# VectorE's order in a gated-attention and expert kernel: routing moved behind the residual, two small operations dropped, loops written out

## The edit

On VectorE the routing of s - 2 (one-hots, sum, reciprocal) moves behind the residual of s - 1; log_sigmoid moves ahead of log_norms; the row numbers (row_ids) and places move behind second_shift. The difference of the two logits is no longer an operation: ScalarE's exponential takes the second logit as bias and the first with scale -1, one activation per tile of tokens, behind the maximum. The reciprocal writes the probability straight into the rows, so its copy is gone. ScalarE does sigmoid and decays ahead of copy_xn and normed_rows. All loops are written out in Python, with the tiny operations behind their waits gone, and in the expert part each scatter waits for its own tile.

```diff
-        def steps(eng, step, count):
-            for s in range(-2, 2):
+        def steps(step, count):
+            for s in range(-2, count + 2):
                 step(s, s % 2, 1 - s % 2)
-            with eng.Fori(0, (count - 4) // 2, 1) as i:
-                step(i * 2 + 2, 0, 1)
-                step(i * 2 + 3, 1, 0)
-            for s in range(count - 2, count + 2):
-                step(s, s % 2, 1 - s % 2)
...
-                    if not isinstance(q, int):
-                        hold_pool(b)
...
-                if isinstance(e, int):
-                    pool.wait_ge(S["y_out"], e * ST + j + 1)
-                elif j in (0, 2):
-                    pool.wait_ge(S["y_out"], e * ST + (2 if j == 0 else ST))
-                if j in (0, 2):
-                    if since(e, 2):
-                        pool.wait_ge(S["held"], (e - 2) * 2 + j // 2 + 1)
-                    hold_pool(2 + b * 2 + j // 2).then_inc(S["held"], 1)
+                pool.wait_ge(S["y_out"], e * ST + j + 1)
...
             def exp_gap(q):
-                act.wait_ge(S["gap_ready"], q + 1)
-                nc.scalar.activation(e_gap[:, :], gap[:, :], ACT.Exp).then_inc(S["egap"], 1)
+                act.wait_ge(S["top"], q * 2 + 1)
+                for t in range(TT):
+                    nc.scalar.activation(e_gap[:, t:t + 1], top[:, t, 0:1], ACT.Exp, bias=top[:, t, 1:2],
+                                         scale=-1.0).then_inc(S["egap"], 1)
...
                 if within(s + 1, SEQS):
                     norm_kv(s + 1)
+                    sigmoid(s + 1)
+                    decays(s + 1, o)
                 if within(s + 2, SEQS):
                     copy_xn(s + 2, b)
                 if within(s - 1, SEQS):
                     normed_rows(s - 1, o, 0)
-                if within(s + 1, SEQS):
-                    sigmoid(s + 1)
-                    decays(s + 1, o)
...
-            def logit_gap(q):
-                nc.vector.tensor_tensor(gap[:, :], top[:, :, 1], top[:, :, 0], ALU.subtract).then_inc(S["gap_ready"], 1)
...
-            def chance(q):
+            def chance(q, b):
                 dve.wait_ge(S["p_chain"], q * 2 + 1)
-                nc.vector.reciprocal(p_one[:, :], e_sum[:, :]).then_inc(S["p_chain"], 1)
+                nc.vector.reciprocal(rows[:, b, :, 0, C], e_sum[:, :]).then_inc(S["p_chain"], 1)
...
-                dve.wait_ge(S["p_chain"], q * 2 + 2)
-                nc.vector.tensor_copy(rows[:, b, :, 0, C], p_one[:, :]).then_inc(S["rows_ready"], 1)
+
+            def row_ids(q, b):
                 for c in range(TOP_K):
                     nc.vector.tensor_copy(rows[:, b, :, c, C + 1].bitcast(i32),
                                           pair_ids[:, c, bass.ds(q * TT, TT)]).then_inc(S["rows_ready"], 1)
...
                     key_value(s, b, 2)
-                if within(s - 2, SEQS):
-                    logit_gap(s - 2)
-                    one_hot(s - 2)
                 if within(s - 1, SEQS):
                     gate_o(s - 1, o)
-                if within(s - 2, SEQS):
-                    sum_of_two(s - 2)
-                    add_hot(s - 2)
                 if within(s, SEQS):
                     scan(s, b, 2)
-                if within(s - 2, SEQS):
-                    chance(s - 2)
-                if within(s, SEQS):
                     key_value(s, b, 3)
                 if within(s - 1, SEQS):
                     residual(s - 1, o)
+                if within(s - 2, SEQS):
+                    one_hot(s - 2)
+                    sum_of_two(s - 2)
+                    add_hot(s - 2)
+                    chance(s - 2, b)
                 if within(s, SEQS):
                     scan(s, b, 3)
...
                 if within(s - 1, SEQS):
                     second_mean(s - 1)
                 if within(s + 1, SEQS):
+                    log_sigmoid(s + 1)
+                if within(s + 1, SEQS):
                     log_norms(s + 1)
-                if within(s - 2, SEQS):
-                    places(s - 2, b)
                 if within(s - 1, SEQS):
                     second_shift(s - 1)
-                if within(s + 1, SEQS):
-                    log_sigmoid(s + 1)
+                if within(s - 2, SEQS):
+                    row_ids(s - 2, b)
+                    places(s - 2, b)
+                if within(s + 1, SEQS):
                     norm_k(s + 1, o)
```

More of the change, by code:

```diff
@@ L60, in preln_gla_moe @@
         spare = sb("spare", [P, T])
-        hold_v = sb("hold_v", [P, 1])
-        hold_p = sb("hold_p", [P, 6])
         eps_rms = sb("eps_rms", [P, 1])
@@ L115, in preln_gla_moe @@
         end = sb("end", [P, TOP_K])
-        gap, e_gap, e_sum, p_one = (sb(n, [P, TT]) for n in ("gap", "e_gap", "e_sum", "p_one"))
+        e_gap, e_sum = sb("e_gap", [P, TT]), sb("e_sum", [P, TT])
         hot = sb("hot", [P, TT, 3, EXPERTS], bf16)
@@ L160, in preln_gla_moe @@
             "osq_ready den_ps r_o rsilu_ready y_ready x1_ps x1_ready ln2_stats ln2 shift_ready xn2_ready "
-            "x2T_ps x2T_ready lg_ps top hot_ready hots_ready base_ready gap_ready egap pos_ps pos_read route p_chain "
+            "x2T_ps x2T_ready lg_ps top hot_ready hots_ready base_ready egap pos_ps pos_read route p_chain "
             "seen_ready rows_ready slot_ready sent "
-            "xe0 xe1 w1_0 w1_1 w2_0 w2_1 xeT_ps xhi_ready xlo_ready w1hi_ready w1lo_ready h_ps relu_done hsq_done ye_ps y_out landed_even landed_odd held tagged cleared pair0 pair1 pair2 pair3 first_sum total stored"
+            "xe0 xe1 w1_0 w1_1 w2_0 w2_1 xeT_ps xhi_ready xlo_ready w1hi_ready w1lo_ready h_ps relu_done hsq_done ye_ps y_out landed_even landed_odd tagged cleared pair0 pair1 pair2 pair3 first_sum total stored"
         ).split():
@@ L168, in preln_gla_moe @@
         xe_in, w1_in, w2_in = [S["xe0"], S["xe1"]], [S["w1_0"], S["w1_1"]], [S["w2_0"], S["w2_1"]]
-        def steps(eng, step, count):
-            for s in range(-2, 2):
-                step(s, s % 2, 1 - s % 2)
-            with eng.Fori(0, (count - 4) // 2, 1) as i:
-                step(i * 2 + 2, 0, 1)
-                step(i * 2 + 3, 1, 0)
-            for s in range(count - 2, count + 2):
+        def steps(step, count):
+            for s in range(-2, count + 2):
                 step(s, s % 2, 1 - s % 2)
         def within(n, count):
-            return not isinstance(n, int) or 0 <= n < count
+            return 0 <= n < count
         def since(n, k):
-            return not isinstance(n, int) or n >= k
+            return n >= k
         def landed_before(e, b):
-            return (e - b) // 2 * (ST * 16) if isinstance(e, int) else (e - b) * (ST * 8)
+            return (e - b) // 2 * (ST * 16)
         def arrived(e, b):
[L197 to L204, removed]
+            return (e - b) // 2 * 16 + 16
         block = ctx.enter_context(nc.Block())
@@ L248, in _ @@
                 load(s, s, 1 - s)
[L249 to L252, removed]
+            for s in range(2, EXPERTS - 1):
+                load(s, s % 2, 1 - s % 2)
             for b in range(2):
@@ L343, in step @@
                     dispatch(s - 2, b, 1, 1)
-                if isinstance(s, int) and s == 1:
+                if s == 1:
                     pool.wait_ge(S["filled"], EXPERTS * 16)
-            steps(pool, step, SEQS)
+            steps(step, SEQS)
             pool.wait_ge(S["cleared"], -(-CLEAR // (ST * C)) * 16)
             def scatter(e, b, j):
-                if isinstance(e, int):
-                    pool.wait_ge(S["y_out"], e * ST + j + 1)
-                elif j in (0, 2):
-                    pool.wait_ge(S["y_out"], e * ST + (2 if j == 0 else ST))
-                if j in (0, 2):
-                    if since(e, 2):
-                        pool.wait_ge(S["held"], (e - 2) * 2 + j // 2 + 1)
-                    hold_pool(2 + b * 2 + j // 2).then_inc(S["held"], 1)
+                pool.wait_ge(S["y_out"], e * ST + j + 1)
                 nc.gpsimd.indirect_dma_start(
@@ L368, in step @@
                         scatter(s, b, j)
-            steps(pool, step, EXPERTS)
+            steps(step, EXPERTS)
         @block.scalar
@@ L390, in norm_x @@
             def norm_x(q):
-                if isinstance(q, int):
-                    act.wait_ge(S["ln1_shift"], (q + 1) * TT)
+                act.wait_ge(S["ln1_shift"], (q + 1) * TT)
                 if since(q, 1):
@@ L507, in normed_rows @@
                 for t in range(TT):
-                    nc.scalar.activation(rows[:, b, t, c, 0:C], x1[:, bass.ds(q * TT + t, 1), :].rearrange("p n c -> p (n c)"), ACT.Identity, bias=ln2_shift[:, t:t + 1],
+                    nc.scalar.activation(rows[:, b, t, c, 0:C], x1[:, q * TT + t, :], ACT.Identity, bias=ln2_shift[:, t:t + 1],
                                          scale=ln2_rstd[:, t:t + 1]).then_inc(S["xn2_ready"], 1)
@@ L559, in step @@
                     copy_q(s + 2, b)
-                if isinstance(s, int) and s < 1:
+                if s < 1:
```

(37 more changed lines are left out.)

## The computation

```python
# attention: x is (8, 256, 128); 16 heads of 8
xn = layernorm(x)
q, k, v = (rmsnorm(xn @ W) for W in (Wq, Wk, Wv))
gt = log_sigmoid(xn @ Wgt) / 16.0
# per head: S_t = exp(g_t) * S_{t-1} + k_t^T v_t ;  o_t = q_t @ S_t
x = x + (silu(xn @ Wg) * rmsnorm(o)) @ Wo
# experts
xf = layernorm(x)
top_logits, top_idx = top_k(xf @ w_g.T, 2)
router_probs = softmax(top_logits)          # of two logits
rank = place of the token in its expert, first choices before second ones
valid = rank < capacity                     # 640
buf[expert, rank] = xf                      # rows of each expert
out = x + sum(prob * (relu(buf @ c_fc) ** 2) @ c_proj)
```

## The kernel as it stood

| | us |
|---|---|
| median of 3 runs | 243.12 |
| range | 243.06 to 244.19 |
| the profiled execution, its own time | 243.79 |
| its span in the trace | 242.1 |

### One profiled run, no edit

The page is one execution under the profiler, slowest core; times in us unless marked ns, Lnnn a source line. Parts: engine busy times, 40 slices in busy tenths (PEclk is TensorE's granted clock), DMA queues, the critical chain, the costliest instruction groups (busy, mean ns, idle before and its releaser), DMA issues.

```text
span 242.1 us, 4262 instructions
## 1 busy us (share of the span) xinstructions
PE 187.8 (78%) x1167; PEld 160.7 (66%) x1167; DVE 174.6 (72%) x554; ACT 116.0 (48%) x289; POOL 130.5 (54%) x149
## 2 busy tenths in 40 slices
PE   6679999968789887878834874999999999997000
PEld 4367878755666665557632763999999999997000
DVE  3799899989999999999933402666866865854035
ACT  4678787586565857554054102536436426421000
POOL 7016545468494875858573450046846755778500
PEclk9979999999999999995895696799999999999955
DMA  3999930000000000000000113315514524211087
GB/s 99 269 235 186 283 124 0 0 27 22 12 22 11 33 11 22 22 4 33 11 33 22 37 44 110 98 28 159 173 37 160 164 51 163 61 46 39 29 272 248
DMA packets 25393, 20.59 MB, mean 85 GB/s; under 512 B 2304, under 2 KB 21520, under 8 KB 25376
## 3 DMA queue, kind: packets, MB, share of 16 engines
q1 hardware_dynamic: 23072, 16.15, 25.4%
q0 software_dynamic: 2304, 4.24, 5.2%
HBM read 10.34 MB, written 10.56 MB: 86 GB/s over the span
## 4 chain that ended last, share of the span: by engine, by line
DVE 25%; PE 22%; issue 21%; DMA 14%; POOL 7%; ACT 4%; SPq 2%; DVEq 1%; POOLq 1%; ACTq 0%
PE wide L1132 7%; PE bank L1144 7%; DMA xe<-slots 7%; DVE state L702 6%; POOL pairs L360 3%; DVE wide L691 3%; DVE gap L751 3%; DMA pair_in<-pairs 3%; POOL slots L323 2%; DMA slots<-rows,slot 2%; PE bank L1119 2%; DMA xall<-L_attn_x 2%; PE wide L1029 2%; PE bank L978 1%; DVE x L714 1%
## 5 line engine op out<-in xcount | busy, mean ns | idle before, releaser
L302 POOL TENSOR_TENSOR qs<-state,qT 128x512 f32<-128x512 f32 x32 | 41.0, 1281 | 33.2 <-DVE state L702 33.0
L360 POOL DMA_INDIRECT pairs<-y,tags x40 | 43.2, 1079 | 12.4 <-issue 11.3
L323 POOL DMA_INDIRECT slots<-rows,slot x32 | 31.8, 993 | 19.0 <-issue 8.0
L702 DVE TENSOR_TENSOR_SCAN state<-decay,wide 128x512 f32<-128x512 f32 x32 | 38.6, 1207 | 0.3 <-ACT decay L428 0.2
L1144 PE MATMUL bank<-w,h 128*128 128x128 f32 x320 | 37.1, 275 | 1.7 <-issue 1.7
L1144 PEld LDWEIGHTS bank<-w,h 128*128 128x128 f32 x320 | 36.6, 192 | 1.9 <-issue 1.9
L1016 PE MATMUL wide<-qs,pick 128*128 128x256 f32 x128 | 34.3, 400 | 2.0 <-POOL qs L302 1.5
L878 DVE TENSOR_TENSOR h<-h_relu 128x640 f32<-128x640 f32 x32 | 26.3, 821 | 5.7 <-ACT h_relu L585 5.3
L1016 PEld LDWEIGHTS wide<-qs,pick 128*128 128x128 f32 x128 | 22.8, 194 | 8.8 <-POOL qs L302 5.5
L585 ACT ACTIVATE h_relu<-wide 128x640 f32<-128x640 f32 x32 | 22.1, 706 | 12.2 <-PE wide L1132 9.0
L895 DVE TENSOR_SCALAR y<-bank,tags 128x128 f32<-128x128 f32 x40 | 13.4, 348 | 19.0 <-PE bank L1144 19.0
(11 more groups left out here) (140 smaller groups left out, 399.6 us busy)
## 6 DMA issues: line engine op xcount, KB each, us to landing
slots<-empty_rows SPq DMA_DIRECT2D x8, 325.0 KB, 9.6
xe<-slots SPq DMA_DIRECT2D x8, 325.0 KB, 3.2
w<-L_ffn_c_fc SPq DMA_DIRECT2D x8, 256.0 KB, 3.6
w<-L_ffn_c_proj SPq DMA_DIRECT2D x8, 256.0 KB, 3.7
pair_in<-pairs SPq DMA_DIRECT2D x4, 512.0 KB, 5.6
pairs<-zero_rows SPq DMA_DIRECT2D x6, 320.0 KB, 8.0
out<-x SPq DMA_DIRECT2D x4, 256.0 KB, 2.5
pairs<-y,tags POOLq DMA_INDIRECT x40
```

Of the source, the lines that this page charges most:

```text
L302: nc.gpsimd.tensor_tensor(qs[:, j % 2, :].rearrange("p (e t) -> p e t", e=2), state[:, j % 2, :].rearrange("p (e t) -> p e t", e=2), qT[:, ...
L323: nc.gpsimd.indirect_dma_start(out=slots, out_offset=bass.IndirectOffsetOnAxis(ap=slot[:, b, t, c:c + 1].bitcast(u32), axis=0), in_=rows[: ...
L360: nc.gpsimd.indirect_dma_start(out=pairs, out_offset=bass.IndirectOffsetOnAxis(ap=tags[:, b, j, 1:2].bitcast(u32), axis=0), in_=y[:, b, j, ...
L702: nc.vector.tensor_tensor_scan(state[:, j % 2, :], decay[:, b, :], VE[j % 2], 0.0, ALU.mult, ALU.add).then_inc(S["scan_done"], 1)
```

## Forecast, written ahead of the run

The prediction took VectorE, almost without a pause, to bound the attention part and TensorE the experts. From 243.1 us it took 4.5 (six steps), 0.8 (scatters) and 0.5 (loops): 237.3 us, between 233.3 and 241.0.

## On the chip

New time over old: 1.0074, so slower.

| | before | changed |
|---|---|---|
| median, us | 243.26 (5 runs) | 245.57 (5 runs, 244.38 to 245.87) |
| ratio to before | | 1.0074, 95% interval 1.0039 to 1.0108 |
| span in the trace, us | 242.1 | 243.8 |
| busy, us: PE, DVE, ACT, POOL | 187.8, 174.6, 116.0, 130.5 | 186.7, 170.5, 117.7, 122.5 |

The account below looks back on a forecast made before the run.

Parts of the forecast that it names:

- 0.75 us a step: Attention part: net gain per step after waits come back, of 2.1 us removed; 4.5 us over six steps.
- the way to a slower kernel of 245 us: Attention steps: sigmoid and decays delay transposes, logits and maximum; savings lost, 0.3 us more in six steps; slower 0.05.
- the 1.3 us that the forecast gives to scatters and loops: Expert end and loop seams: 0.8 us from scatters waiting for their own tiles, 0.5 us from written-out loops.
- 2.1 us away with the logit difference and the probability's copy: VectorE, each attention step: removing the two operations saves 1.2 and 0.9 us.
- a wait for the gate's factor: VectorE at the output gate's product: arrives about 2.2 us sooner after a slot, waits 0.6 us for GpSimd's input.
- a hold of one of the small routing operations: VectorE behind the residual: one small operation may be held during GpSimd's next product, 0.5 to 1.1 us.
- 0.5 us at their seams: Loops written out: may give 0.5 us more where the loops' seams were.
- 0.8 us behind the last expert: Behind the experts: five scatters, each waiting for its own tile, start the last at 226.4 instead of 227.20.

## Afterwards

### Why the prediction was wrong

The forecast was 237.3 us (233.3 to 241.0) against 243.1 before; measured were 245.57 against 243.26, a ratio of 1.0074 (1.0039 to 1.0108). The main cause: the new orders on VectorE and ScalarE cost 6 to 7 us, since with both put back, and the rest of the change kept, the kernel took 239.37 us (ratio 0.9801, 0.9751 to 0.9852). Of the 6.3 us between those two traces 3.0 lie in the opening (where the granted clock differs too, 0.91 against 1.00 from 12 to 48 us), 1.85 at the end of the attention part, 0.7 in the four steps between, and 0.9 up to the first expert output, where it was 0.76 against 0.89 (146 to 160 us); the experts gave 0.2 back.

**What failed first: the sum was made from one middle step, and the opening was not in it.** It took 0.75 us a step, worked out from one step in the middle, six times, and put the opening at nothing. The prediction named sigmoid and decays ahead on ScalarE only as the way to a slower kernel of 245 us: the normed rows and logits come later, all that was saved is lost and 0.3 us more in each of six steps. That this lies near the measured 245.57 is luck. They act by another path and at another place, and its sum, 243.1 plus 1.8, leaves out the 1.3 us that the forecast gives to scatters and loops. In the opening ScalarE's copy of the transposed input (xnT) stands behind them, 0.92 us. And r_kv (the scale of keys and values), ahead of all these, waits for a sum that VectorE now does behind log_sigmoid: it starts 2.28 us behind log_kv, the logarithm that the sum is made from, and 1.30 in the kernel before. The copy starts at 16.15 us instead of 14.39 and TensorE's projection of keys at 16.55 instead of 14.81; the first slots come 2.34 us later. With ScalarE's order alone put back they came at 49.64 instead of 51.21 us and the kernel took 243.66 us; 0.4 us of that lead was there before the order could act. In a middle step that delay is hidden: with it taken away a step still took 14.31 us. How much of the opening is the order and how much the clock (0.91 from 12 to 48 us in the changed kernel, 0.95 before, 1.00 with the orders back) was not separated.

**The middle step was mis-sized.** That the two small operations were long because GpSimd's product ran was right. Forecast: 2.1 us away with the logit difference and the probability's copy; 0.6 back as a wait for the gate's factor and 0.5 to 1.1 as a hold of one of the small routing operations; 0.75 us won a step. Measured: 0.59 us back as that wait, and 1.2 us more in the one-hots (1.45 us instead of 0.26), above the range of the hold. Against a kernel with only its loops written out (14.27 us a step) the changed one has 14.31: nothing is won. The 0.3 us that 2.1 less 0.6 and 1.2 would still leave were not traced. Both holds had been counted as the operations' own cost; they belong to GpSimd's products and are paid by the next operation that can be held. With one of GpSimd's products cut to half its columns (and that half left out) the one-hots took 0.80 us instead of 1.45 and a step 13.6 instead of 14.25. With the orders as before and both operations gone, the one-hots lasted 1.48 us and the copies of the row numbers 1.04 us, and a step took 14.13 us. The Trainium skill, "SBUF — State Buffer", "Who interferes with whom", says that VectorE and GpSimd share a port pair, held for a whole instruction, and that a VectorE instruction with two SBUF inputs (against a GpSimd one that reads SBUF), or a copy in a two-port mode, waits for it, while one with at most one SBUF input outside those modes does not. The traces agree: the one-hots (two SBUF inputs) and log_sum (1.10 us when it meets a product, 0.41 when free) were held, and the copies too (1.04 us, 0.22 when free); in what mode these ran no trace shows. log_sigmoid with one operand in PSUM (0.66 us beside a product) and the statistics with one input (0.45) were not.

**The end of the attention part was missed.** There VectorE idles, and order is latency. The one-hots of the seventh sequence start at 129.68 us, behind the gate's product, which waits 1.75 us for GpSimd, and behind the residual. With VectorE's routing alone put back among the scans they started at 124.34, and the last dispatch came 34.55 instead of 35.70 us behind the fifth slots: 1.15 us.

**The written-out loops were under-rated.** Forecast: 0.5 us at their seams and 0.8 us behind the last expert. The kernel before with nothing but its loops written out took 240.27 us, ratio 0.9857 (0.98 to 0.9914): 3.4 us, with 0.27 in each of the four steps measured. Behind the last expert, where each scatter waits for its own tile alone, it was only 0.2 us: from the start of its last scaled tile to that of the last scatter 2.92 us became 2.68. This gain hid half of what the new orders cost.

**What held:** VectorE's pace sets the middle steps (0.65 us off the held one-hots was 0.65 us off the step), and the expert part hardly moved (67.90 and 67.62 us from first output to last scatter).

TensorE's 1.64 us wait for the one-hots at the rank matmul in the changed kernel sets little of the step. With the routing back among the scans it is gone, while the one-hots are held longer (2.02 us) and TensorE waits 0.86 us for the gate's output; a step took 14.04 instead of 14.31 us.

### What to carry to other kernels

When an operation lasts far longer than another of its size (here 1.30 us on two numbers), find whose instruction ends with it, and ask which operation inherits the wait when this one is dropped. Here two things took such a wait away: log_sigmoid, with its operand in PSUM, beside the product instead of log_sum (steps of 14.31 instead of 14.90 us), and a shorter product (13.6 instead of 14.25). And cost an order on every stretch where it applies, above all the opening and the end, where the pipeline is not full: a place in ScalarE's list that cost nothing in a middle step delayed the opening's copy by 0.9 us.

### What the runs showed of the hardware

A VectorE instruction on at most 32 elements a partition lasted 1.94 us, through two GpSimd instructions that followed each other without a gap (0.73 and 1.27 us): the waiting engine did not get in between. Dropping two VectorE operations that GpSimd had held, 1.30 and 0.94 us long, shortened a step by 0.14 us, as the next ones were held in their place (1.48 and 1.04 us). Halving a GpSimd product's columns took it from 1.28 to 0.74 us, and 0.65 us off VectorE's one-hots.

With the loops written out and the holding operations gone a step was 0.27 us shorter. How that is shared between branches, holding operations and coarser waits was not tried.
